# A graph-attention kernel's prologue: two places for h's halves, six masks on VectorE, part of q and k loaded in front

## The edit

It does three things, all in SETUP or at the start of the first batch. The halves of h get two places in turn: pairs 0 and 2 use `h16` as before, pairs 1 and 3 a part of `msg16` that is free then, each with its own semaphore for the transpose. Six of the eight masks go from GpSimd to VectorE, each just ahead of the copy of the same tile's turned adjacency; GpSimd keeps the last two, under a semaphore of its own, and the first batch waits for these only where it uses their buffers (unit 8) or their rows. SyncE loads the part of the first group's q and k that the first two pairs of row tiles make (nodes 0 to 511) as soon as their stores have landed, in front of the store of the last pair; the loads of the other nodes stay where all loads were, and are half as wide. The first scores wait for both parts of the loads.

```diff
--- before.py
+++ after.py
@@ -109,6 +109,13 @@
 ADJ_LOADS = (0, 9, 11, 13, 13, 14, 15, 15)
 
 
+
+DVE_MASKS = 6
+
+
+FIRST_NODES = 2 * 2 * P
+
+
 WEIGHTS_HI = 5, 11
 WEIGHTS_LO = 8, 13
 
@@ -225,6 +232,8 @@
                f"x{self.flip}": 16 * ((norms + 1) // 2), f"x{1 - self.flip}": 16 * (norms // 2)}
         out |= {n: norms for n in ("vareps", "rstd", "negmean", "relu", "hhi", "hlo")}
         out["ht"] = 16 * norms
+        if self.front and not self.own:
+            out["ht"] = out["ht1"] = 16 * norms // 2
         out |= {n: tails for n in ("xbias", "x1done")}
         out |= {n: 2 * tails for n in ("m32", "msghi", "msglo", "ownbias", "self", "base")}
         if self.prev:
@@ -275,6 +284,12 @@
         last = [k for k in (range(BLOCKS) if own else range(-BLOCKS, 0)) if self.block_of(k)[1] == m % QB][-1]
         return last + 1
 
+    def turned_h(self, order):
+
+        if self.before:
+            return self.count("ht", 16 * order + 16)
+        return self.count(("ht", "ht1")[order % 2], 16 * (order // 2) + 16)
+
     def known(self, name, n):
 
         return n > 0 or self.before is not None and name in self.before.totals()
@@ -384,7 +399,9 @@
         s_whi = sem("s_whi")
         s_wlo = sem("s_wlo")
         s_adj16 = sem("s_adj16")
+        s_qkfirst = sem("s_qkfirst")
         s_mask = sem("s_mask")
+        s_maskpool = sem("s_maskpool")
         s_adjtp = sem("s_adjtp")
         s_adjt = sem("s_adjt")
 
@@ -416,7 +433,7 @@
             "hlo",
 
             "side",
-            "ht",
+            "ht", "ht1",
             "qk32",
             "qkhi",
             "qklo",
@@ -459,9 +476,14 @@
                           qk_of[batch % 2][which, part, g].rearrange("(h p) n -> p h n", p=DH)[:, :, nodes]
                           ).then_inc(done, 16)
 
+        def h16_of(r, order):
+
+            return msg16[:, 2:4, :, :] if r is SETUP and order % 2 else h16
+
         def h_lo(eng, r, order):
+            halves = h16_of(r, order)
             eng.wait_ge(*r.count("hhi", order + 1))
-            eng.tensor_tensor(h16[:, 1, :, :], h32[:, :, :], h16[:, 0, :, :],
+            eng.tensor_tensor(halves[:, 1, :, :], h32[:, :, :], halves[:, 0, :, :],
                               ALU.subtract).then_inc(r.sems["hlo"], 1)
 
         def halves_of(kind, n):
@@ -596,8 +618,8 @@
                     read = r.before.last_reader(r.before.norms[order - 2])
                     sp.wait_ge(*r.count("side", read - len(r.before.pieces)))
                 sp.dma_start_transpose(turned_of(r, r.plan.norms[order]).rearrange("p a t c n -> p (a t c) n"),
-                                       h16[:, :, :, :].rearrange("p a t c -> p (a t c)")
-                                       ).then_inc(r.sems["ht"], 16)
+                                       h16_of(r, order)[:, :, :, :].rearrange("p a t c -> p (a t c)")
+                                       ).then_inc(r.turned_h(order)[0], 16)
 
             def keep_qk(r, n, which, b):
                 if n == 0 and r.known("qk1", 0):
@@ -720,11 +742,17 @@
                         keep_qk(r, n, 1, b)
                     for n in r.plan.piece_at(s, "v", 2):
                         keep_v(r, n)
+                    if r is SETUP and s == FRONT_ALONE[2][1] + 2:
+                        sp.wait_ge(*r.count("qkept", 32))
+                        sp.wait_ge(*r.count("kkept", 32))
+                        for which in (1, 0):
+                            for rows in range(4):
+                                rows_of_qk(sp, 0, 0, s_qkfirst, which, rows, slice(0, FIRST_NODES))
                     if r is SETUP and s == FRONT_ALONE[3][1] + 3:
                         sp.wait_ge(*r.count("qkept", 64))
                         sp.wait_ge(*r.count("kkept", 64))
                         for rows in range(4):
-                            load_qk(0, 0, r.sems["qk0"], 0, rows)
+                            load_qk(0, 0, r.sems["qk0"], 0, rows, slice(FIRST_NODES, N))
                     for i in r.plan.piece_at(s, "a", 2):
                         if i % 2:
                             store(r, i // 2, b)
@@ -759,6 +787,8 @@
                     pe.wait_ge(*r.count("masked", u - 1))
                 if u == 0:
                     pe.wait_ge(*r.count("qk0", 0))
+                if u == 0 and r is ROUNDS[0]:
+                    pe.wait_ge(s_qkfirst, 16 * QK_DMAS)
                 if u == 1 and r is ROUNDS[0]:
                     pe.wait_ge(*r.count("v32", -1))
                 if u == 8 * r.first_block(1):
@@ -866,7 +896,7 @@
                 if kind == "f":
                     pe.wait_ge(s_whi, 1)
                     pe.wait_ge(s_wlo, 1)
-                    pe.wait_ge(*r.count("ht", 16 * n + 16))
+                    pe.wait_ge(*r.turned_h(n))
                 bank_read(r, kind, n)
                 for which in range(2):
                     col = (WQ, WK)[which] + P * "fs".index(kind)
@@ -1027,7 +1057,9 @@
                 _, _, hh, qt = r.unit(u)
                 act.wait_ge(*r.count("tp", 2 * u + 1))
                 if r is ROUNDS[0] and u == 0:
-                    act.wait_ge(s_mask, NT)
+                    act.wait_ge(s_mask, DVE_MASKS)
+                if r is ROUNDS[0] and u == 8:
+                    act.wait_ge(s_maskpool, NT - DVE_MASKS)
                 nc.scalar.copy(probs_t[:, u // 8 % 2, hh, 0:4, P * qt:P * qt + P],
                                t_ps[:, 0, :].rearrange("p (k q) -> p k q", k=4)).then_inc(r.sems["copy0"], 1)
 
@@ -1177,7 +1209,7 @@
                         act.wait_ge(*r.count("qkept", 64))
                         act.wait_ge(*r.count("kkept", 64))
                         for rows in range(4):
-                            rows_of_qk(act, 0, 0, r.sems["qk0"], 1, rows)
+                            rows_of_qk(act, 0, 0, r.sems["qk0"], 1, rows, slice(FIRST_NODES, N))
 
             a_round(SETUP)
             for r in ROUNDS:
@@ -1192,6 +1224,11 @@
                 nc.vector.tensor_copy(adj_t[:, :, P * t:P * t + P],
                                       t_ps[:, t % 2, :].bitcast(F16).rearrange("p (j q) -> p j q", j=NT),
                                       saturate=False).then_inc(s_adjt, 1)
+
+            def adj_mask(t):
+                dve.wait_ge(s_adjload[t], 16)
+                nc.vector.tensor_scalar(mask_add[:, t, :], adj_raw[:, t, :], 0.0, NEG, ALU.is_equal,
+                                        ALU.mult).then_inc(s_mask, 1)
 
             def weight_lo(i):
                 at = (slice(0, WV), slice(WV, W_COLS))[i]
@@ -1225,8 +1262,10 @@
                 elif r.known("tp", before + 1):
                     dve.wait_ge(*r.count("tp", 2 * before + 2))
                     dve.wait_ge(*r.count("plo", before + 1))
-                if r is ROUNDS[0]:
+                if r is ROUNDS[0] and 2 * qb + qt < DVE_MASKS:
                     dve.wait_ge(s_mask, 2 * qb + qt + 1)
+                elif r is ROUNDS[0]:
+                    dve.wait_ge(s_maskpool, 2 * qb + qt + 1 - DVE_MASKS)
                 nc.vector.tensor_tensor_reduce(
                     out=probs_of(u), in0=s_ps[:, u % 2, :], in1=mask_add[:, 2 * qb + qt, :], scale=-1.0,
                     scalar=3e38, op0=ALU.add, op1=ALU.min, accum_out=neg_max[:, u:u + 1]).then_inc(r.sems["masked"], 1)
@@ -1235,7 +1274,9 @@
                 _, _, hh, qt = r.unit(u)
                 dve.wait_ge(*r.count("tp", 2 * u + 2))
                 if r is ROUNDS[0] and u == 0:
-                    dve.wait_ge(s_mask, NT)
+                    dve.wait_ge(s_mask, DVE_MASKS)
+                if r is ROUNDS[0] and u == 8:
+                    dve.wait_ge(s_maskpool, NT - DVE_MASKS)
                 nc.vector.tensor_copy(probs_t[:, u // 8 % 2, hh, 4:KT, P * qt:P * qt + P],
                                       t_ps[:, 1, 0:(KT - 4) * P].rearrange("p (k q) -> p k q", k=KT - 4)
                                       ).then_inc(r.sems["copy1"], 1)
@@ -1278,9 +1319,11 @@
 
             def h_hi(r, order):
                 dve.wait_ge(*r.count("relu", order + 1))
-                if r.known("ht", order):
+                if r is not SETUP:
                     dve.wait_ge(*r.count("ht", 16 * order))
-                nc.vector.tensor_copy(h16[:, 0, :, :], h32[:, :, :]).then_inc(r.sems["hhi"], 1)
+                elif order >= 2:
+                    dve.wait_ge(*r.turned_h(order - 2))
+                nc.vector.tensor_copy(h16_of(r, order)[:, 0, :, :], h32[:, :, :]).then_inc(r.sems["hhi"], 1)
 
             def qk_hi(r, kind, n):
                 dve.wait_ge(*r.count("qk32", r.plan.projected(kind, n) + 1))
@@ -1363,6 +1406,8 @@
                     for u in r.plan.unit_at(s, 1):
                         probs_hi(r, u)
                     side(r, s)
+                    if r is SETUP and s - 1 in ADJ and ADJ.index(s - 1) < DVE_MASKS:
+                        adj_mask(ADJ.index(s - 1))
                     if r is SETUP and s - 1 in ADJ:
                         adj_turned(ADJ.index(s - 1))
 
@@ -1393,7 +1438,7 @@
```

(4 more changed lines are left out.)

## What the kernel has to compute

```python
def reference(x, adj, Wq, bq, Wk, bk, Wv, bv, Wo, bo, W, b):
    h = relu(layernorm(x))
    q, k, v = (split_heads(h @ w.T + c) for w, c in ((Wq, bq), (Wk, bk), (Wv, bv)))
    scores = where(adj == 0, -inf, q @ k.T / sqrt(32))     # per batch and head, 1024 x 1024
    x = x + merge_heads(softmax(scores) @ v) @ Wo.T + bo
    h = relu(layernorm(x))
    mi, mj = h @ W[:, :256].T, h @ W[:, 256:].T
    a = adj.astype(float)
    return x + a.sum(1)[None, :, None] * (mi + b) + einsum('ij,bjo->bio', a, mj)
```

## Where the time went without the edit

| | before |
|---|---|
| median of 3 runs | 1346.94 us (1345.12 to 1351.03) |
| profiled execution, its own time | 1343.61 us |
| its span | 1341.8 us |
| granted TensorE clock, mean | 0.991 |
| PE busy | 1247.8 us, 93% |
| DVE busy | 1154.9 us, 86% |
| ACT busy | 1136.5 us, 85% |
| POOL busy | 899.4 us, 67% |
| DMA moved | 184.54 MB, mean 138 GB/s |

### One profiled run, no edit

One profiled execution on the slowest core, in us unless ns is written; L12 is line 12 of the kernel. 1 busy time (PEld: TensorE's weight loads), 2 busy tenths in 40 slices (PEclk: granted clock), 3 DMA queues, 4 the chain that ended last, 5 costly groups with the idle time before them and its releaser, 6 DMA issues.

```text
span 1341.8 us, 34033 instructions
## 1 busy us (share of the span) xinstructions
PE 1247.8 (93%) x11846; PEld 856.3 (64%) x11846; DVE 1154.9 (86%) x2700; ACT 1136.5 (85%) x2227; POOL 899.4 (67%) x1337
## 2 busy tenths in 40 slices
PE   3689998999999999999999999899999999899898
PEld 2456755677656775577755776567765777557555
DVE  6599999888898989889898888988899898887884
ACT  5499888988898888988889888898889888898792
POOL 6656667766687666866677766876668666684562
PEclk8799999999999999999999999999999999999999
DMA  8586647566675665668666675676656667842332
GB/s 260 150 178 141 158 116 146 127 145 159 123 150 132 152 145 133 131 134 162 142 131 134 131 163 127 141 127 154 150 128 141 142 147 149 166 96 68 95 68 56
DMA packets 467082, 184.54 MB, mean 138 GB/s; under 512 B 361568, under 2 KB 456160, under 8 KB 466912
## 3 DMA queue, kind: packets, MB, share of 16 engines
q1 hardware_dynamic: 466336, 181.31, 61.3%
q10 hardware_dynamic: 576, 1.05, 0.4%
HBM read 64.82 MB, written 33.55 MB: 73 GB/s over the span
## 4 chain that ended last, share of the span: by engine, by line
PE 61%; issue 10%; ACT 10%; DVE 8%; POOL 6%; DMA 3%; SPq 1%; DVEq 0%; ACTq 0%; POOLq 0%
PE t_ps L780 16%; PE s_ps L769 11%; PE o_ps L802 9%; PE side_ps L955 7%; PE side_ps L858 4%; ACT probs L1023 3%; PE o_ps L808 3%; PE side_ps L917 3%; PE side_ps L889 2%; ACT probs_t L1031 2%; POOL probs L1425 2%; DVE probs L1248 2%; ACT h L1049 2%; DVE probs L1230 1%; PE o_ps L817 1%
## 5 line engine op out<-in xcount | busy, mean ns | idle before, releaser
L1230 DVE CUSTOM_DVE_ANT_0 probs<-s_ps,mask_add 128x1024 f32<-128x1024 f32 x504 | 615.2, 1221 | 126.4 <-PE s_ps L769 121.1
L1023 ACT ACTIVATE probs<-probs,neg_max 128x1024 f32<-128x1024 f32 x504 | 583.1, 1157 | 94.6 <-DVE neg_max L1230 93.3
L1425 POOL TENSOR_TENSOR probs<-probs 128x256 f16<-128x256 f32 x504 | 349.0, 693 | 336.9 <-DVE probs L1248 336.2
L780 PEld LDWEIGHTS t_ps<-ident,probs 128*128 128x128 f32 x3024 | 352.4, 141 | 176.5 <-issue 77.6
L780 PE MATMUL t_ps<-ident,probs 128*128 128x128 f32 x3024 | 425.0, 275 | 41.1 <-ACT probs_t L1031 33.8
L1031 ACT COPY probs_t<-t_ps 128x512 f32<-128x512 f32 x512 | 298.0, 582 | 47.7 <-PE t_ps L780 41.7
L769 PE MATMUL s_ps<-k_op,q_op 128*128 128x512 f16 x1024 | 308.1, 383 | 12.7 <-DMA k_op<-qk_next 9.2
L1239 DVE COPY probs_t<-t_ps 128x256 f32<-128x256 f32 x512 | 211.2, 413 | 2.4 <-PE t_ps L780 2.0
L802 PE MATMUL o_ps<-probs_t,v_op 128*32 128x256 f32 x3072 | 205.1, 385 | 4.3 <-DVE o L1261 4.1
L1248 DVE CAST probs<-probs 128x256 f16<-128x256 f32 x504 | 186.3, 370 | 1.6 <-ACT probs L1023 1.3
L769 PEld LDWEIGHTS s_ps<-k_op,q_op 128*128 128x128 f16 x1024 | 86.8, 98 | 100.7 <-DVE neg_max L1230 44.1
(11 more groups left out here) (106 smaller groups left out, 1405.0 us busy)
## 6 DMA issues: line engine op xcount, KB each, us to landing
x_in<-in_x SPq DMA_DIRECT2D x62, 256.0 KB, 3.0
probs_t<-probs SPq DMA_TRANSPOSE x512, 2.5
qk_other<-qk SPq DMA_DIRECT2D x32, 256.0 KB, 2.5
out<-base SPq DMA_DIRECT2D x32, 256.0 KB, 2.4
v_next<-m SPq DMA_DIRECT2D x24, 256.0 KB, 2.4
v_op<-v_next SPq DMA_DIRECT2D x16, 384.0 KB, 3.7
qk_next<-qk SPq DMA_DIRECT2D x24, 256.0 KB, 2.6
q_op<-qk_next SPq DMA_DIRECT2D x20, 256.0 KB, 3.6
```

Source lines behind the costliest of these rows:

```text
L780: mm = pe.transpose(t_ps[:, half, P * j:P * j + P], probs_of(u)[:, P * k:P * k + P], ident32[:, :])
L1023: nc.scalar.activation(at, at, ACT.Exp, bias=neg_max[:, u:u + 1], scale=-1.0, accum_out=row_sum[:, u:u + 1]).then_inc(r.sems["exp"], 1)
L1230: nc.vector.tensor_tensor_reduce(out=probs_of(u), in0=s_ps[:, u % 2, :], in1=mask_add[:, 2 * qb + qt, :], scale=-1.0, scalar=3e38, op0=ALU ...
L1425: nc.gpsimd.tensor_tensor(probs16[:, u % 4, 1, :], probs_of(u)[:, KT * P:N], probs16[:, u % 4, 0, :], ALU.subtract).then_inc(r.sems["plo"], 1)
```

## On the chip

The kernel needs nearly the same time, 0.41% less.

| | before | after |
|---|---|---|
| median | 1347.03 us (1345.07 to 1351.03, 8 runs) | 1342.30 us (1340.78 to 1345.92, 8 runs) |
| ratio | 1 | 0.9959, 95% interval 0.9942 to 0.9975 |
| profiled execution | 1343.61 us | 1342.64 us |
| its span | 1341.8 us | 1340.9 us |
| granted TensorE clock, mean | 0.991 | 0.992 |

The kernel is faster by 4.7 us by the medians. By the interval it is 3.4 to 7.8 us.

The account below looks back on a forecast made before the run. Before the first batch's attention, waits through VectorE and the normalised halves, then DMA, were taken to bound the kernel. 5.4 minus 1 plus about 1 gave 5.4 us gained: 1341.5 us, range 1336.5 to 1346.

Parts of the forecast that it names:

- The mechanism that it named first: Loads behind the last store of q and k: the remaining 1 MB at 216 GB/s ends about 5.4 us sooner.
- The cost on the other side: Last group's store of q and k, before the first scores: it goes out about 1 us later than before.
- The shift passes to the end: After the first batch's attention: the untouched steady loop sets the pace, so any shift of the first scores reaches the end unchanged.
- The step that failed: VectorE before the last group's halves: four masks at 0.9 us add 3.4 us, two places remove about 2.1 us.
- the 2.1 us foreseen: Second pair's halves on VectorE: two places remove about 2.1 us of the wait at the first transpose.
- The rival mechanism: Last store in a full DMA queue: early loads delay it 5 us, masks 3.4 more; about 1350 us, chance of slower 0.05.
- The clock term: TensorE before the first scores: about 1 us gained if shorter idle keeps its granted clock from the 0.52 level.

## Afterwards

### Why the prediction was right in its time, and where a step was wrong

The forecast was 1341.5 us and a gain of 5.4; measured were 1342.3 us and 4.7 (ratio 0.9959, 0.9942 to 0.9975). The mechanism that it named first, shorter loads behind the last store of q and k, was the main one. That the sum came so near is in part luck: two of its terms were too large, and the delay of that store came about by another way than foreseen.

**The main cause: half of the q and k loads is gone from behind the last store.** With those loads alone put back behind it, places and masks as changed, the kernel took 1347.34 us and its ratio to the kernel before is 0.9992 (0.9978 to 1.0007): no gain can be measured any more. In the traces the stretch from the first issue of the loads behind the store to the first scores fell from 11.74 to 7.12 us, 4.62 us. The prediction put this term at 5.4 us, as 1 MB at 216 GB/s; but that division gives 4.6 us (4.9 for eight loads of 128 KB, which are 1.05 MB), so its rate was right and its division wrong. The cost on the other side was foreseen at about 1 us and is 1.23: the last store is issued 0.66 us later (34.05 against 33.39) and takes 0.55 us longer to land. Sum at the first scores: 50.69 to 47.30 us, 3.39 us earlier.

**Places and masks have a part of their own in the traces.** With all loads put back the scores start at 49.35 us, still 1.34 us earlier than before. The last store was issued 0.87 us later (about 1 us was foreseen), but landed in 2.63 us instead of 5.10, with the DMA queues almost empty (78 GB/s instead of 330 in 34 to 36 us); the sum had nothing for that. The early loads as the only change bring the scores to 49.31 us, 1.38 us earlier, and the time to 1345.38 us (ratio 0.9980, 0.9967 to 0.9993). So either part alone is worth about 1.4 us at the scores, both together 3.39. The timed runs do not show the 1.34 us of places and masks; their interval neither shows nor excludes it.

**The shift passes to the end, as predicted.** The first exponential of the first batch comes 3.16 us earlier, that of the fifth batch 3.28, the last one 2.90. The trace of before may have begun luckily: the kernel with the early loads alone has the same code up to the first projection and starts it at 15.31 us, 0.4 us later than before (14.92). If that head start reached the scores, which these traces do not show, the shift would be about 3.6 us, an estimate, at the edge of the interval of the timed runs (3.4 to 7.8 us). What the remaining microsecond of the medians is, these runs do not settle.

**The step that failed: four masks on VectorE cost the last store 3.4 us and take back what the second place for h's halves gives, as if VectorE alone set when that store goes out.** The store needs two things: its halves from VectorE, and SyncE, which in its program order first has to issue the eight early loads (3.87 us in the kernel after). The prediction left SyncE out. The traces of the six kernels show both (us; the first two rows have no early loads):

| kernel | halves done | SyncE past the early loads | last store issued | it lands | first scores |
|---|---|---|---|---|---|
| before: one place, masks on GpSimd | 33.36 | none | 33.39 | 38.89 | 50.69 |
| two places, masks on VectorE | 34.23 | none | 34.26 | 37.29 | 49.35 |
| early loads, one place, masks on GpSimd | 33.86 | 36.26 | 36.30 | 42.19 | 49.31 |
| early loads, one place, masks on VectorE | 36.09 | 35.81 | 36.12 | 41.31 | 48.15 |
| early loads, two places, masks on GpSimd | 34.06 | 34.47 | 34.51 | 40.52 | 47.58 |
| after: early loads, two places, masks on VectorE | 34.02 | 33.81 | 34.05 | 40.11 | 47.30 |

In each row the store goes out within 0.05 us of the later of the two. With the early loads as the only change it goes out 2.91 us later than before, and 2.4 us of that is SyncE's issue, as its data was ready at 33.86 us. The second place brings it forward by 1.79 us (36.30 to 34.51), or 2.07 with the masks on VectorE (36.12 to 34.05), near the 2.1 us foreseen: the loads begin sooner, and with the masks on VectorE the halves are ready sooner too. The masks were foreseen to cost 3.4 us, and a mask takes 0.69 us on VectorE and not 0.9. With one place they do make the halves 2.23 us later (33.86 to 36.09), but SyncE would not have sent the store sooner. With two places the halves are ready at the same time with and without them (34.02 and 34.06 us): without them VectorE stood idle for 1.99 us between 22 and 34 us, and the store was issued at 34.51, right behind the loads. So the store of the kernel after is somewhat later than before, as foreseen, but masks taken off VectorE do not bring it forward. Each row is a single execution, and TensorE's clock differed among them (in 26 to 30 us it was 0.50 in the kernel after and 1.00 with the masks back on GpSimd), so tenths of a microsecond between rows are not to be read.

In the timed runs, masks back on GpSimd made no difference (1342.80 us against 1342.30). One place for the halves took 1345.14 us with the masks on VectorE, 2.8 more than two places, and 1345.38 us with them on GpSimd, 2.6 more. The intervals of single ratios overlap, and the traces show less, 0.85 and 1.73 us at the scores; but both pairs and both traces go the same way, so the places count beside the early loads, while their exact worth stays open.

The Trainium skill ("DMA: Bandwidth & Descriptors", section "Issuing engines are not separate DMA queues") says that DMAs from several issuing engines interleave on the same 16 DMA engines, and that spreading the issue only saves sequencer time, usually small beside the DMA. The first half agrees with this trace: the first store of v, issued by SyncE at 41.97 us behind its own loads, landed at 47.82, 0.5 us after the loads that ScalarE had issued too. The second agrees for one load (up to 0.49 us of issue, a median of 5.4 to 5.6 us to landing), but eight in a row ahead of the store add up: with the early loads as the only change, 2.4 us of issue time were on the chain of waits.

**The rival mechanism was real, but smaller.** The prediction named as its strongest danger that the early loads would sit in front of the last store in a full DMA queue and delay it by their own 5 us. They do sit there: with two places and the masks on VectorE the store landed 5.65 us after its issue with them and 2.63 us after it without them, so they cost it 3.0 us. It is less than what they save behind the store (4.9 us: the stretch from the first of those loads to the scores is 11.99 us without early loads and 7.12 with them).

**The clock term did not come.** About 1 us was set down for a shorter idle of TensorE that might keep its granted clock. The idle fell from 9.21 to 5.89 us, but the clock was at 0.50 by 45 to 48 us all the same (0.52 before), and the gain grew only from 3.16 us at the first exponential to 3.49 at the third. By the traces the forecast's sum was thus some 1.7 us too large (0.8 in the loads' term, 0.7 in the clock's, 0.2 in the later store). That the medians' 4.7 us lie nearer to it than the traces' 3.2 to 3.6 is, as far as these runs show, luck.

### What to carry to other kernels

When a store gates a block of loads, loading early what already lies in memory pays by the part of the block that leaves the gated stretch, less what those loads add to the store's own landing; both numbers stand in the rows of the store and of the loads. Count the issuing engine as a stage of its own: eight issues at 0.48 us are 3.9 us in program order, and a store behind them waits whatever the compute engines do. A store then goes out at the later of its data and its place in that order, so what is spared on the other side wins nothing. Judge a part of a combined change by leaving it out of the whole as well as by trying it alone, for here places and masks alone gave nothing that the timed runs could measure, the early loads alone 0.2%, and all together 0.4%.

### What the runs showed of the hardware that was not expected

The mask of 128x1024 from int32 to bf16 took 0.69 us on VectorE (in the kernel after) and 3.63 us as its median on GpSimd (in the kernel before), a factor of five; at 0.9 us it had been set too high by the estimate from the cast of half the width. The second half of a store of 2 x 128 KB landed 2.63 us after its issue on DMA queues with little in them (78 GB/s) and 5.65 us after it with 1 MB of loads ahead. TensorE's clock fell to half (0.50, its 1.2 GHz level) in the shorter wait before the first scores (5.89 us idle) as it had in the longer one (9.21 us).
